# One fused four-layer kernel: sorting keys of layer 2 placed between sampling tiles, two working tiles moved to PSUM, one convolution in four column tiles, and the two experts of layer 1 side by side

## The diff under test

Four things are changed. The keys of layer 2 are made and sorted in other memory, in pieces that VectorE runs between the 64 tiles of the sampling loop; only the splitting of the sorted keys stays where it was. In both graph loops the message tile and three small index tables lie in PSUM instead of SBUF. The offset convolution computes four blocks at a time, each in 32 columns of the array, and transposes the four together. In layer 1 the two experts use two halves of the array at once (rows for the up, columns for the down matmuls), the gates are multiplied into the weights and the output bias as GpSimd copies them, one image ahead, and a matmul with two stacked identities adds the two experts and turns the result back to tokens.

```diff
...
-        edges = [idx_all, lo_all.bitcast(I32)]
+        edges = [[idx_all, lo_all.bitcast(I32)], None]
+        key_homes = [(key[0], key[1], rank, hi_all), tuple(BIG[:, k * EC:(k + 1) * EC] for k in range(4))]
...
-        iota_hi = sb("iota_hi", [P, NT])
+        iota_row, iota_hi, iota_many = ps[7][:, 0:P], ps[7][:, P:P + NT], ps[7][:, P + NT:P + 2 * NT]
...
-        msg = sb("msg", [P, GT, ROW_S])
+        msg = ps[6][:, 0:GT * ROW_S].rearrange("q (t f) -> q t f", t=GT)
...
+        edges[1] = [carve(at + k * EC, EC, P, I32) for k in range(2)]
...
+            if l == 0:
+                sp_edges(sp, 0)
...
+        def pool_spans(pool, l):
+            pool.wait_ge(sem("counted"), l + 1)
+            nc.gpsimd.partition_all_reduce(spans[:, 1].rearrange("q k b -> q (k b)"), spans[:, 0].rearrange("q k b -> q (k b)"), P, RMAX).then_inc(sem("spanned"), 1)
         def pool_gat(pool, l):
-            pool.wait_ge(sem(f"counted{l}"), 1)
-            nc.gpsimd.partition_all_reduce(spans[:, 1].rearrange("q k b -> q (k b)"), spans[:, 0].rearrange("q k b -> q (k b)"), P, RMAX).then_inc(sem(f"spanned{l}"), 1)
+            if l == 0:
+                pool_spans(pool, 0)
...
-        def dve_edge_keys(dve, ch, l):
+        def dve_mark_keys(dve, ch, l):
             dve.wait_ge(sem(f"edges_loaded{l}"), 32)
-            src, dst = edges
-            a, b = key
+            src, dst = edges[l]
+            a, b, rank, valid = key_homes[l]
             ai, bi, ri = a.bitcast(I32), b.bitcast(I32), rank.bitcast(I32)
...
             ch(nc.vector.memset(cnt[:, 0:1], 0.0))
             for j in range(SECTIONS):
                 ch(nc.vector.tensor_scalar(b, a, bits_of(KEY_ONE + (SECTIONS - 1 - j) * BUCKET_KEY), 0.0, ALU.is_ge, ALU.add, accum_out=cnt[:, j + 1:j + 2]))
+                if j % 4 == 3:
+                    yield
...
+        def dve_fill_keys(dve, ch, l):
+            a, b, rank, valid = key_homes[l]
+            ri = rank.bitcast(I32)
             ch(nc.vector.tensor_tensor_scan(rank, ones_wide, valid, 0.0, ALU.add, ALU.subtract))
             ch(nc.vector.scalar_tensor_tensor(rank, valid, float(16 * EC), rank, ALU.mult, ALU.add))
-            dve.wait_ge(sem(f"spanned{l}"), 1)
+            yield
...
+                if j % 2:
+                    yield
             ch(nc.vector.tensor_scalar(ri, b, float(BUCKET_KEY), float(KEY_ONE + FLAG - BUCKET_KEY), ALU.mult, ALU.add))
             ch(nc.vector.tensor_tensor(a, a, rank, ALU.max))
+            yield
...
+        def dve_sort_keys(dve, l):
             turn = 0
+            key = key_homes[l]
             block_size = 2
...
                     turn = 1 - turn
                     half //= 2
+                    yield
                 block_size *= 2
-            sorted_bits = key[turn].bitcast(I32)
-            other, spare = key[1 - turn].bitcast(I32), rank.bitcast(I32)
+            assert turn == 0
...
-            dve_edge_keys(dve, ch, l)
+            if l == 0:
+                for _ in dve_mark_keys(dve, ch, 0):
+                    pass
+                for _ in dve_fill_keys(dve, ch, 0):
+                    pass
+                for _ in dve_sort_keys(dve, 0):
+                    pass
+            dve_split_keys(dve, ch, l)
...
-                lane.issue(nc.vector.tensor_tensor(many_lo[s], over(lo_wide[:, bass.ds(counted_column, GT)], P, 2), over(iota_lo, GT, 1), ALU.is_equal))
+                lane.issue(nc.vector.tensor_tensor(many_lo[s], over(lo_wide[:, bass.ds(counted_column, GT)], P, 2), over(iota_row, GT, 1), ALU.is_equal))
...
+        W1_picked = [[W1[:, (8 + 2 * k + j) * P:(9 + 2 * k + j) * P] for j in range(2)] for k in range(2)]
+        W2_picked = [[W2[:, (8 + 2 * k + j) * C:(9 + 2 * k + j) * C] for j in range(2)] for k in range(2)]
+        def pe_l1experts(pe):
+            def up(i):
+                b = i // 2
+                pe.wait_ge(sem("picked"), 8 * (b + 1))
+                if i >= 2:
+                    pe.wait_ge(sem("l1_hid"), 2 * i - 2)
+                for r in range(2):
+                    nc.tensor.matmul(ps[2 * (i % 2) + r][:, :], W1_picked[b % 2][r][r * C:(r + 1) * C], BIG[r * C:(r + 1) * C, i * BLK:(i + 1) * BLK], start=True, stop=True).then_inc(sem("l1_up"), 1)
+            def down(i):
+                pe.wait_ge(sem("l1_hid"), 2 * i + 2)
+                if i >= 2:
+                    pe.wait_ge(sem("l1_copied"), i - 1)
+                nc.tensor.matmul(ps[4 + i % 2][0:C, :], W2_picked[i // 2 % 2][0], hid[2 * (i % 2)], start=True, stop=True)
+                nc.tensor.matmul(ps[4 + i % 2][C:P, :], W2_picked[i // 2 % 2][1], hid[2 * (i % 2) + 1], start=True, stop=True).then_inc(sem("l1_down"), 1)
+            def turn(i):
+                pe.wait_ge(sem("l1_copied"), i + 1)
+                if i >= 2:
+                    pe.wait_ge(sem("l1_out"), i + 3)
+                for j in range(TPB):
+                    mm = nc.tensor.matmul(ps[6 + i % 2][:, j * C:(j + 1) * C], gated[i % 2][:, j * P:(j + 1) * P], twice[:, :], start=True, stop=True)
+                mm.then_inc(sem("l1_turned"), 1)
+            pe.wait_ge(sem("twice_ready"), 1)
+            pe.wait_ge(sem("l1_twin"), 16)
+            up(0)
+            for i in range(NB):
+                if i + 1 < NB:
+                    up(i + 1)
+                down(i)
+                if i:
+                    turn(i - 1)
+            turn(NB - 1)
+        def act_l1experts(act):
+            def gelu(i):
+                if i >= 2:
+                    act.wait_ge(sem("l1_down"), i - 1)
+                for r in range(2):
+                    act.wait_ge(sem("l1_up"), 2 * i + r + 1)
+                    nc.scalar.activation(hid[2 * (i % 2) + r], ps[2 * (i % 2) + r][:, :], ACT.Gelu, bias=b1_picked[:, i // 2 % 2, r:r + 1]).then_inc(sem("l1_hid"), 1)
+            gelu(0)
+            for i in range(NB):
+                if i + 1 < NB:
+                    gelu(i + 1)
+                act.wait_ge(sem("l1_down"), i + 1)
+                if i >= 2:
+                    act.wait_ge(sem("l1_turned"), i - 1)
+                nc.scalar.activation(gated[i % 2], ps[4 + i % 2][:, :], ACT.Copy).then_inc(sem("l1_copied"), 1)
+        def dve_l1experts(dve, ch):
+            for i in range(NB):
+                tiles = slice(i * TPB, (i + 1) * TPB)
+                if i % 2 == 0:
+                    dve.wait_ge(sem("picked"), 4 * i + 8)
+                    ch(nc.vector.tensor_tensor(b2_sum[:, i // 2], b2_picked[:, i // 2 % 2, 0], b2_picked[:, i // 2 % 2, 1], ALU.add))
+                dve.wait_ge(sem("l1_turned"), i + 1)
+                ch(nc.vector.tensor_tensor(acc[:, tiles, :], ps[6 + i % 2][:, 0:TPB * C].rearrange("q (t c) -> q t c", t=TPB), over(b2_sum[:, i // 2], TPB, 1), ALU.add))
+                nc.vector.tensor_tensor(acc[:, tiles, :], acc[:, tiles, :], Y[:, tiles, :], ALU.add).then_inc(sem("l1_out"), 1)
+            dve.wait_ge(sem("l1_out"), NB + 4)
+        def pool_pick(pool):
+            pool.wait_ge(sem("l1_w_loaded"), 48)
+            pool.sem_inc(sem("l1_out"), 4)
+            with pool.Fori(0, B // 2) as pair:
+                for k in range(2):
+                    b = pair * 2 + k
+                    pool.wait_ge(sem("l1_out"), b * 2 + 2)
+                    alone(pool)
+                    for j in range(2):
+                        gate = G[:, bass.ds(b * TB, 1), j]
+                        e = pool.value_load(picks[0:1, bass.ds(b * 2 + j, 1)], min_val=0, max_val=7)
+                        nc.gpsimd.tensor_copy(W1_picked[k][j], W1[:, bass.ds(e * P, P)]).then_inc(sem("picked"), 1)
+                        nc.gpsimd.tensor_copy(b1_picked[:, k, j:j + 1], cols[:, bass.ds(e + b1, 1)]).then_inc(sem("picked"), 1)
+                        nc.gpsimd.tensor_tensor(W2_picked[k][j], W2[:, bass.ds(e * C, C)], gate.to_broadcast([P, C]), ALU.mult).then_inc(sem("picked"), 1)
+                        nc.gpsimd.tensor_tensor(b2_picked[:, k, j], rows[:, bass.ds(e * C + b2, C)], gate.to_broadcast([P, C]), ALU.mult).then_inc(sem("picked"), 1)
...
-            sp.dma_start(W1[0:C, 0:8 * P], A["L1_W1"]).then_inc(sem("l1_w_loaded"), 16)
+            for r in range(2):
+                sp.dma_start(W1[r * C:(r + 1) * C, 0:8 * P], A["L1_W1"]).then_inc(sem("l1_w_loaded"), 16)
             sp.dma_start(W2[:, 0:8 * C], A["L1_W2"]).then_inc(sem("l1_w_loaded"), 16)
+            sp.wait_ge(sem("turned_copied"), 2 * NB)
+            sp.dma_start(BIG[C:P, 0:N], UT).then_inc(sem("l1_twin"), 16)
...
+            sp.wait_ge(sem("edges_room"), 1)
+            sp_edges(sp, 1)
...
+            with pool.Fori(0, MARKED_BY // 2) as i:
+                taps(i)
+            pool_spans(pool, 1)
+            with pool.Fori(MARKED_BY // 2, NT // 2) as i:
+                taps(i)
...
+            for q in range(NB // 4):
+                dve.wait_ge(sem("off_turned"), q + 1)
+                for h in range(2):
```

(157 more changed lines are left out.)

74 lines of the change are left out of this document (38 added, 36 removed).

## The computation

```python
x = x + L0_conv(ln_c(x));  t = t + L0_ffn(ln_t(t))   # L0_ffn: graph attention, then experts
x = x + L1_conv(ln_c(x));  t = t + L1_ffn(ln_t(t))
x = x + L2_conv(ln_c(x));  t = t + L2_ffn(ln_t(t))   # L2_ffn: as L0_ffn, with its own edges
x = x + L3_conv(ln_c(x));  t = t + L3_ffn(ln_t(t))

# L2_conv: deformable 3x3 convolution
offset = conv(x, w_off) + b_off                      # 18 channels: (dy, dx) of 9 taps
sampled = sum over 4 corners of take(x, corner(y, x)) * weight   # 9 taps per pixel
out = relu(batch_norm(einsum('bckp,ock->bop', sampled, w) + b))

# L0_ffn and L2_ffn: 262144 edges (src, dst) over nodes, 4 heads
e = leaky_relu(a_src[src] + a_dst[dst])
agg = segment_sum(h[src] * softmax_over_dst(e), dst)
# the scores from agg choose and weigh 2 of 4 experts for every token

# L1_ffn: 8 experts, 2 chosen for a whole image (1024 tokens), with gates w
h = gelu(einsum('nd,edf->enf', xf, W1) + b1)
y = einsum('enf,efd->end', h, W2) + b2
out = layer_norm(sum_e w_e * y_e + x) * gamma + beta
```

## Baseline

| | |
|---|---|
| median of 3 runs | 5328.69 us (5327.93 to 5331.06) |
| time of the profiled execution | 5334.09 us |
| its span | 5332.3 us |
| TensorE busy | 2767.8 us (52%) |
| VectorE busy | 2953.1 us (55%) |
| ScalarE busy | 1542.4 us (29%) |
| GpSimd busy | 2203.3 us (41%) |
| chain that ended last | PE 38%, DVE 23%, POOL 13%, issue 11%, ACT 8%, DMA 6% |

### Its profile

One profiled execution on the slowest core, in us unless ns is written; L12 is line 12 of the kernel. 1 busy time (PEld: TensorE's weight loads), 2 busy tenths in 40 slices (PEclk: granted clock), 3 DMA queues, 4 the chain that ended last, 5 costly groups with the idle time before them and its releaser, 6 DMA issues.

```text
span 5332.3 us, 67977 instructions
## 1 busy us (share of the span) xinstructions
PE 2767.8 (52%) x16531; PEld 1931.1 (36%) x16573; DVE 2953.1 (55%) x5964; ACT 1542.4 (29%) x3896; POOL 2203.3 (41%) x2161
## 2 busy tenths in 40 slices
PE   5400566666666574822332210056666666555698
PEld 2100455555552252322222210045555555225222
DVE  4698466666665525133333369936666666543544
ACT  1100355555543211000000000035555554320444
POOL 1000477777760000077777710037777777000000
PEclk9755555555558755955555555555555555875899
DMA  3000211111110001133333210021111111000000
GB/s 106 18 0 0 26 8 8 8 8 8 8 7 0 4 0 26 42 90 90 91 91 91 90 42 0 0 25 8 8 8 8 8 8 8 0 9 16 1 0 16
DMA packets 142299, 131.49 MB, mean 25 GB/s; under 512 B 86280, under 2 KB 121864, under 8 KB 141240
## 3 DMA queue, kind: packets, MB, share of 16 engines
q0 software_dynamic: 75776, 91.03, 9.4%
q1 hardware_dynamic: 66424, 39.21, 3.3%
HBM read 102.45 MB, written 21.36 MB: 23 GB/s over the span
## 4 chain that ended last, share of the span: by engine, by line
PE 38%; DVE 23%; POOL 13%; issue 11%; ACT 8%; DMA 6%; DVEq 1%; POOLq 0%; ACTq 0%; SPq 0%
PE ps L838 11%; POOL ARENA L1309 11%; DMA got_s<-tab_s,idx_s 5%; PE ps L1106 4%; PE ps L1125 4%; DVE ARENA L609 3%; DVE ARENA L610 3%; PE ps L822 2%; PE ps L1421 2%; POOL got_s L512 2%; PE ps L829 2%; PE ps L427 2%; ACT Y L772 2%; ACT T L772 1%; DVE ARENA L550 1%
## 5 line engine op out<-in xcount | busy, mean ns | idle before, releaser
L512 POOL DMA_INDIRECT got_s<-tab_s,idx_s x1504 | 1498.0, 996 | 539.1 <-issue 404.2
L1309 POOL DMA_INDIRECT ARENA<-quads,idx_q x576 | 654.6, 1137 | 354.9 <-DVE idx_q L1350 179.8
L768 ACT ACTIVATE ARENA<-ARENA,lo_s 128x128 bf16<-128x128 f32 x1504 | 480.4, 389 | 35.0 <-ACT lo_s L764 0.4
L838 PE MATMUL ps<-T 128*128 128x160 f32 x1504 | 465.5, 491 | 12.3 <-DVE T L699 12.3
L838 PE MATMUL ps<-Y 128*128 128x160 f32 x1504 | 459.6, 486 | 15.3 <-DVE Y L699 14.2
L325 PE MATMUL ps<-ident,Y 128*64 128x128 f32 x384 | 62.2, 312 | 773.2 <-DVE Y L308 767.7
L1361 DVE TENSOR_TENSOR ARENA<-ARENA 128x2304 f32<-128x2304 f32 x64 | 163.8, 2560 | 489.7 <-DMA ARENA<-quads,idx_q 489.7
L1046 DVE TENSOR_TENSOR ARENA<-ARENA,ps 128x512 f32<-128x512 f32 x390 | 250.6, 684 | 298.2 <-ACT ARENA L1074 298.2
L838 PEld LDWEIGHTS ps<-T 128*128 128x128 f32 x1504 | 394.9, 330 | 14.7 <-issue 14.4
L838 PEld LDWEIGHTS ps<-Y 128*128 128x128 f32 x1504 | 389.7, 326 | 20.0 <-issue 19.3
L1442 PE MATMUL ps<-ident,ARENA 128*128 128x128 f32 x256 | 69.6, 427 | 542.5 <-DVE ARENA L1365 542.5
(11 more groups left out here) (363 smaller groups left out, 6023.4 us busy)
## 6 DMA issues: line engine op xcount, KB each, us to landing
got_s<-tab_s,idx_s POOLq DMA_INDIRECT x1504
quads<-zerob SPq DMA_DIRECT2D x1, 9344.0 KB, 30.2
ARENA<-quads,idx_q POOLq DMA_INDIRECT x576, 2.7
quads<-Y SPq DMA_DIRECT2D x128, 64.0 KB, 1.7
BIG<-BIG SPq DMA_DIRECT2D x3, 2048.0 KB, 12.0
X<-in_x_tok SPq DMA_DIRECT2D x1, 2048.0 KB, 8.0
ARENA<-in_L_src SPq DMA_DIRECT2D x2, 1024.0 KB, 4.8
ARENA<-in_L_dst SPq DMA_DIRECT2D x2, 1024.0 KB, 7.2
```

Source lines behind the costliest of these rows:

```text
L512: nc.gpsimd.indirect_dma_start(got_s[s][:, t, :], None, tab_s, bass.IndirectOffsetOnAxis(idx_s[s][:, t:t + 1].bitcast(U32), 0)).then_inc(s ...
L768: nc.scalar.activation(apart[:, t, :], iota_lo, ACT.Abs, bias=lo_s[s][:, t:t + 1], scale=-1.0).then_inc(sem(f"apart_ready{l}"), 1)
L838: mm = nc.tensor.matmul(ps[4 + q % 2][:, 0:HI * ROW_S], lo_hot[s][:, t, :], spread[s][:, t].rearrange("q i f -> q (i f)"), start=False, st ...
L1309: nc.gpsimd.indirect_dma_start(got_q[s][:, k, :, :].rearrange("q d c -> q (d c)"), None, quads, bass.IndirectOffsetOnAxis(idx_q[s][:, k:k ...
```

## Forecast, written ahead of the run

Each stage has its own bound: GpSimd gathers in sampling and nearly graph loops, VectorE in the sort, TensorE in the offset convolution. Savings 155 + 95 + 58 + 30 = 338 take 5329 to 4991; predicted 4990 us, range 4910 to 5090.

## Measured

New time over old: 0.941, so faster.

The changed kernel takes 5015.85 us (median of 4, 5010.9 to 5020.66) against 5328.4 us before, a ratio of 0.941 (95% interval 0.9396 to 0.9419). Its profiled span is 5018.9 us against 5332.3.

A forecast was written before the change was run, and what follows sets the result against it.

The forecast's parts named there:

- The keys: Layer 2 sort: some 270 us leave its stage, VectorE work added to the sampling loop returns about 115, net 155 saved.
- The offset convolution: Offset stage, 151 us of TensorE: four column tiles at once leave about a quarter of the matmuls, about 55 us, 95 saved.
- some latency: Offset convolution: what stays beside about a quarter of the matmuls, within the about 55 us left; no size of its own.
- Layer 1: Experts, 149 us at clock 0.50: pairing halves most matmul time, turning back adds perhaps 30; 54 saved, 4 more for a sum.
- copying ahead closes the gaps: Layer 1: copying ahead closes the gaps, part of going from 149 to about 95 us; no size of its own.
- The graph loops: Graph loops: 1504 gathers, 0.05 us above undisturbed, give back at most about 75 us with messages in PSUM; 30 taken.
- The round trip between TensorE and ScalarE at half clock: Graph loops: seems almost as long as the gathers, so 30 us is taken of at most about 75.
- strongest way to the slower side: Whole kernel, slower 0.02: sorts stop gathers fully, column tiles run serially, PSUM adds 0.4 us per visit; 5421 us.

## Review

### Why the prediction was right, and where two of its steps missed

The forecast was 4990 us (4910 to 5090), and 5015.85 came. The main cause of the gain is the sorting of layer 2 moved under the gathers of the sampling loop: with the keys alone put back after the loop the kernel took 5156.81 us, so the move is worth 141 of the 313 us. The offset convolution in four column tiles is worth 81: undone alone, the kernel took 5097.11 us. The experts of layer 1 are worth 43 by the two traces; no run took their change back. The messages and index tables in PSUM are worth 33: with them back in SBUF the kernel took 5049.33 us. The early load of the edges and the unrolled loop, by the windows, add 7.6 and 7.7.

**The keys: mechanism and price as forecast, the rate not worked out.** The prediction had VectorE alone in the stage of keys, its work fitting the wait for gathers in the sampling loop, and a price, since a gather issued under a VectorE multiply with two SBUF operands took 2.56 us in place of 0.94. It put the price at 0.4 to 0.5 us for each microsecond of moved work, 115 us; it measured 125.6 us for the 266.7 that left the stage of keys, or 0.47. The prediction did not derive this rate: the one gather that it cites gives (2.56 - 0.94) / 2.56, or 0.63, so that the size came out is in part luck. That the price comes from the operands was shown by the run in which the second operand of every sort operation came from PSUM: the operations took as long, the gathers under them 0.95 us again, and the kernel 4950.43 us, 65 less. So the sort, 132 operations of 1.22 us or 161 us in all, cost 0.4 us for each of its microseconds. What remains of the price, about 60 us, belongs to the pieces before the sort and cost more, about 0.6 for each microsecond of theirs. About half of it lies in the tiles where sections are filled in by operations of 2.35 us with two SBUF inputs, whose gathers took 3.04 us, in tiles of 16.1 us where 12.9 is usual; the rest in the first nine tiles, where the keys are made and counted (20 us), and in two tiles of 18.2 us.

The Trainium skill says, in SBUF — State Buffer, section Who interferes with whom, that a VectorE instruction with two SBUF inputs contends with a GpSimd instruction that reads SBUF, and that one with at most one SBUF input, outside the two-port modes, does not. The traces agree: 1.92 us for a gather, whose indices lie in SBUF, under an operation with two SBUF operands, 0.95 under one whose second operand came from PSUM.

**The offset convolution: mechanism right, gain 10 us too large.** The prediction took 151 us down to about 55 by a quarter of the matmuls, a saving of 95. The matmuls did fall to a quarter: four blocks in 7.93 us, where one took 7.99. The prediction counted "some latency" and overlooked the 128 stores that lay out the corner table for the gathers. Before, the last was issued at 2178.85, and the slow convolution held the first gather back until 2268.24. Now the last was issued at 2115.91 and the first gather came at 2118.61: the stores had become the stage's limit. The indices were ready 14 us before, and 84.5 us were saved in place of 98.

**Layer 1: the step "copying ahead closes the gaps" failed, and the clock hid part of it.** The prediction took half of TensorE's matmul time away, added 30 us for turning back, and had the gaps close: 58 us with the sum made inside the loop; 43 came. The groups of TensorE in this stage, of the kernel before and of the changed one (busy us, mean ns, idle before and its releaser):

```profile
L912 PE MATMUL ps<-BIG,W 64*128 x64 | 60.4, 1097 | 33.1 <-POOL b_picked L986 33.1
L920 PE MATMUL ps<-W,ARENA 128*128 128x64 f32 x256 | 58.8, 424 | 0.0
```

```profile
L952 PE MATMUL ps<-BIG,W 64*128 64x512 f32 x64 | 29.1, 1008 | 38.3 <-POOL b_picked L1027 38.3
L958 PE MATMUL ps<-ARENA,W 128*64 128x512 f32 x32 | 25.9, 906 | 0.0
L959 PE MATMUL ps<-ARENA,W 128*64 128x512 f32 x32 | 25.9, 905 | 0.0
L966 PE MATMUL ps<-twice,ARENA 128*128 128x64 f32 x128 | 21.7, 326 | 0.0
```

The two pairs each fell to about half (60.4 to 29.1; 58.8 to 25.9, the two experts at the same time), and turning back cost 21.7. But part of that is the clock: it was 0.53 in this stage before and 0.67 after, where the prediction had counted with 0.50. Windows of one block of the changed kernel (up, down and turning back), one at each level:

```profile
1884.92:1888.02 3.10, 3.10 (x18) 1.47 (x16) 0.00 (x0) 2.18 (x4) 0.00 (x0) 1.00 0.03 8
1963.81:1969.62 5.81, 5.81 (x16) 2.58 (x17) 0.00 (x0) 1.86 (x3) 0.00 (x0) 0.50 0.00 0
```

A block takes 5.81 us at 1.2 GHz and 3.10 at 2.4 GHz. All 16 blocks at 1.2 GHz would be 93 us, an estimate from these rows, near the 89 that half of 117.52 and 30 for turning back make: the pairing did what was forecast. But TensorE was busy only 74. By this estimate about 19 of the 43 us came from the clock, which the prediction did not foresee. Why it rose was not tested.

The wait for the picked weights did not close; it grew from 33.1 to 38.3 us. It has two parts. Between images it was 3.7 us seven times before and 3.9 to 4.0 us six times after. The buffer for the next image comes free when VectorE has added up the last block of the image two before. TensorE turns that block back immediately before the up matmuls that need the new weights, and takes its work in order, so it stands still while VectorE adds (1.8 us) and GpSimd copies (2.2 us). The buffer is thus freed too late to copy ahead; that is read from the program and these rows, and a third buffer was not tried. The other part is the first wait, 7.57 us before and 14.54 after:

```profile
1878.08 0.28 POOL L1026 TENSOR_TENSOR W<-W,G 128x64 f32 x1 [7.21 <-issue]
```

GpSimd stood 7.21 us before its first multiply, the one that puts the gate into the weights, with no wait in the program at that place; the copies of before had no such gap. Its cause is open.

**The graph loops: right, 30 forecast, 32 measured.** The gathers gave back 0.05 us each, 76 us in all, as the prediction read from 996 against 944 ns. Less than half of it shortened the loops. The prediction held that the round trip between TensorE and ScalarE at half clock was next, and the chain that ended last agrees, though no run tested it: the scatter matmuls rose from 11% to 16% of the span, and the wait for the gathered rows, 5% before, is gone from the list:

```profile
PE ps L880 16%; POOL ARENA L1357 13%; PE ps L1143 4%; PE ps L864 4%; PE ps L1162 4%; PE ps L871 3%; ACT Y L814 2%; ACT T L814 2%; ACT T L819 2%; ACT Y L819 2%; POOL got_s L525 2%; PE ps L432 2%; DVE ARENA L639 2%; DVE ARENA L640 2%; PE ps L1148 1%
```

As its strongest way to the slower side the prediction had, among others, messages in PSUM costing 0.4 us more to hand over in each visit. It took that 0.4 from no row, and no run shows it: the loops became shorter.

The miss of the total, 26 us to the short side of the forecast gain, is then these two steps: 10 of the offset stage and 15 of layer 1. In layer 1 the help of the clock, about 19 us by the estimate, made a larger miss smaller.

### What to carry to other kernels

Idle time of VectorE under GpSimd's gathers is usable but has a price, and the price is set by where the operands lie: here 0.47 us of delay for each microsecond of moved work with both operands in SBUF in most of it, and nothing measurable for a tensor_tensor with one operand in PSUM. Before the matmuls of a stage are cut to a quarter, look for what runs beside them and was hidden under them; here stores issued over 73 us took back 14 of 98. A copy "one ahead" closes a gap only if its buffer comes free a whole step earlier: check what releases it, and what the waiting engine has in its order before the work that needs it. When a stage became faster, compare the granted clock before the gain is put down to the change.

### What the runs showed of the hardware that had not been expected

A delayed gather waits for the end of one VectorE operation only, although the next follows at once: under back-to-back sort operations of 1.22 us a gather of 1.92 us ended 0.8 us after the operation it had started under, while the next was running, and the gather that started between two operations kept its 0.95 us. So the price depends on the length of the single operation: 1.9 us for a gather under one of 1.22 us, 3.04 under one of 2.35, 5.06 under a running sum (a scan over two SBUF inputs) of 4.42.

Not every long VectorE operation delays gathers. While sections are counted, the changed kernel runs four operations of 2.29 us with one tensor operand and a running sum in a tile. The timeline of VectorE, and that of GpSimd, in such a tile:

```profile
2198.82 2.29 DVE L567 TENSOR_SCALAR_CACHE_REDUCE BIG<-BIG 128x2048 f32<-128x2048 f32 x1
...
2201.15 2.29 DVE L567 TENSOR_SCALAR_CACHE_REDUCE BIG<-BIG 128x2048 f32<-128x2048 f32 x1
...
2208.13 0.17 DVE L1408 COPY idx_q<-ARENA 128x9 int32<-128x9 int32 x1
```

```profile
2200.07 0.94 POOL L1357 DMA_INDIRECT ARENA<-quads,idx_q  x1 [0.30 <-issue]
2201.32 0.94 POOL L1357 DMA_INDIRECT ARENA<-quads,idx_q  x1 [0.30 <-issue]
...
2209.08 2.52 POOL L1357 DMA_INDIRECT ARENA<-quads,idx_q  x1 [4.31 <-DVE idx_q L1408]
```

The gathers keep their 0.94 us, but the four pieces are too long for the tile: the next indices come at 2208.13 and GpSimd waits 4.31 us. This is the other way to pay, lateness in place of blocking; over the loop it is small, 13.1 us of the gathers' idle time. GpSimd has such a pause of its own: before the reduction over partitions that runs once between two gathers of the loop it stood 5.77 us, waiting for nothing that the profile shows, for 0.50 us of work, and that tile took 18.2 us.
